# A new order of work inside each attention group, with the causal mask added on VectorE

**Trace summary.** The page is one execution under the profiler, slowest core; times in us unless marked ns, Lnnn a source line. Parts: engine busy times, 40 slices in busy tenths (PEclk is TensorE's granted clock), DMA queues, the critical chain, the costliest instruction groups (busy, mean ns, idle before and its releaser), DMA issues.

```text
span 1767.4 us, 31547 instructions
## 1 busy us (share of the span) xinstructions
PE 1631.2 (92%) x9888; PEld 1352.8 (77%) x9888; DVE 1317.7 (75%) x3520; ACT 1072.8 (61%) x3970; POOL 908.1 (51%) x1253
## 2 busy tenths in 40 slices
PE   4888999999999999899999999989999999999988
PEld 2767777788877887778877788777887788878876
DVE  5778878677777778687776877768778677777755
ACT  2766776656666566656566666756566556666640
POOL 3555556454465455554465454655456454465420
PEclk9999999999999999999999999999999999999998
DMA  3122243022211222112211112112121022211211
GB/s 113 58 95 84 74 150 146 28 72 84 72 61 49 72 72 85 37 49 96 79 54 61 49 72 100 37 57 72 72 85 58 28 72 74 82 49 49 74 47 48
DMA packets 23682, 124.49 MB, mean 70 GB/s; under 512 B 3024, under 2 KB 7520, under 8 KB 10720
## 3 DMA queue, kind: packets, MB, share of 16 engines
q1 hardware_dynamic: 21984, 118.02, 18.7%
q0 software_dynamic: 1536, 4.46, 0.8%
HBM read 105.69 MB, written 16.78 MB: 69 GB/s over the span
## 4 chain that ended last, share of the span: by engine, by line
PE 60%; DVE 16%; POOL 14%; ACT 5%; issue 4%; DMA 0%; SPq 0%; DVEq 0%; POOLq 0%
PE pj L881 8%; PE pj L883 7%; PE pj L882 7%; PE tp L965 6%; PE ov L883 4%; PE ov L882 4%; POOL ropeA L368 3%; PE ov L881 3%; PE tp L945 3%; POOL rms L376 3%; PE sc L883 3%; PE sc L882 3%; PE sc L881 3%; POOL ropeA L385 2%; PE op L881 2%
## 5 line engine op out<-in xcount | busy, mean ns | idle before, releaser
L368 POOL TENSOR_TENSOR ropeA<-ropeA,ropeB 128x384 f32<-128x384 f32 x256 | 259.5, 1014 | 388.5 <-DVE ropeB L643 387.9
L501 ACT ACTIVATE pT<-tp 128x128 fp32r<-128x128 f32 (+3 forms) x512 | 227.5, 444 | 279.2 <-PE tp L965 276.1
L488 ACT ACTIVATE prob<-sc,nbias 128x128 f32<-128x128 f32 (+3 forms) x512 | 271.4, 531 | 198.1 <-DVE nbias L665 192.4
L676 DVE TENSOR_TENSOR pT<-tp,pT 128x128 fp32r<-128x128 f32 (+3 forms) x512 | 248.9, 486 | 158.3 <-ACT pT L501 155.1
L392 POOL TENSOR_SCALAR prob<-prob,rsum 128x128 f32<-128x128 f32 (+3 forms) x384 | 189.6, 497 | 314.7 <-DVE rsum L670 307.7
L665 DVE TENSOR_REDUCE nbias<-sc 128x1 f32<-128x128 f32 (+3 forms) x512 | 239.9, 482 | 87.9 <-PE sc L955 85.7
L965 PE MATMUL tp<-ident_f,prob 128*128 128x128 f32 x1280 | 234.7, 283 | 40.3 <-DVE qkT L656 22.0
L881 PE MATMUL pj<-W,ln1T 128*128 128x512 f32 x512 | 227.1, 444 | 13.6 <-DVE ropeB L643 10.5
L385 POOL TENSOR_TENSOR ropeA<-ropeA,rinv 128x384 f32<-128x384 f32 x256 | 210.9, 844 | 45.9 <-DVE rinv L650 45.2
L965 PEld LDWEIGHTS tp<-ident_f,prob 128*128 128x128 f32 x1280 | 148.4, 141 | 106.7 <-POOL prob L392 51.9
L469 ACT ACTIVATE sq_junk<-pj 128x128 f32<-128x128 f32 x768 | 201.1, 275 | 27.5 <-PE pj L883 25.5
(11 more groups left out here) (120 smaller groups left out, 4143.0 us busy)
## 6 DMA issues: line engine op xcount, KB each, us to landing
W<-w_split SPq DMA_DIRECT2D x58, 1024.0 KB, 4.8
WE<-w_split SPq DMA_DIRECT2D x30, 1024.0 KB, 4.8
w_split<-W SPq DMA_DIRECT2D x8, 1024.0 KB, 6.6
staging<-in_w_slices SPq DMA_DIRECT2D x12, 512.0 KB, 4.4
w_split<-WE SPq DMA_DIRECT2D x4, 1024.0 KB, 5.7
out_h<-h SPq DMA_DIRECT2D x7, 512.0 KB, 3.0
staging<-in_wo SPq DMA_DIRECT2D x4, 512.0 KB, 4.4
emb<-in_table,idx_all POOLq DMA_INDIRECT x32, 3.0
```

What stands on the lines that cost most here:

```text
L368: nc.gpsimd.tensor_tensor(ropeA[:, t], ropeA[:, t], ropeB[:, t], ALU.add)\
L488: nc.scalar.activation(prob[:, u % 4, 0:w], sc[u % 2][:, 0:w], ACT.Exp, bias=nbias[:, u:u + 1], accum_out=rowsum[:, u:u + 1]).then_inc(s_e ...
L501: nc.scalar.activation(pT[:, u // NT, 0, 0:t + 1, t * P:(t + 1) * P], tp[u % 2][:, 0:t + 1, :], copy).then_inc(s_pTh, 1)
L676: nc.vector.tensor_tensor(pT[:, r, 1, 0:t + 1, cols], tp[u % 2][:, 0:t + 1, :], raw(pT[:, r, 0, 0:t + 1, cols]), ALU.subtract)\
```

**Old kernel.**

| what | value |
| --- | --- |
| time, median of three | 1773.13 us (1772.74 to 1781.45) |
| profiled execution, its own time | 1769.23 us |
| its span | 1767.4 us |
| busy, TensorE matmuls | 1631.2 us, 92% |
| busy, VectorE | 1317.7 us, 75% |
| busy, ScalarE | 1072.8 us, 61% |
| busy, GpSimd | 908.1 us, 51% |
| chain of waits that ended last | PE 60%, DVE 16%, POOL 14%, ACT 5%, issue 4% |
| granted TensorE clock, mean | 0.987 |

**Reference program.**

```python
h = take(emb_weight, ids) + 2 * (take(lora_A.T, ids) @ lora_B.T)          # 8 x 512 tokens, D = 256
x = layernorm(h)
q, k, v = x @ wq, x @ wk, x @ wv                                           # 16 query heads, 8 key/value heads of 128
q, k = rope(rms_norm(q) * wq_n), rope(rms_norm(k) * wk_n)
s = q @ k.T / sqrt(128) + causal_mask                                      # 512 x 512 per head
h = h + (softmax(s) @ v) @ wo
x = layernorm(h)
w = softmax(top2(x @ gate.T))
h = h + sum_e w[e] * (x @ expert_w[e].T)                                   # 8 experts, 2 used per token
```

**Change tried.** The mask matmul is gone. VectorE adds the mask while it takes the row maximum, in one operation on two inputs (score and mask) that writes the masked and negated scores back to their bank and gives the negated maximum; the exponential takes scale -1. The value tiles are split one by one straight from the projection's bank, with two buffers of V, where before a raw copy of all four was split at once. The layer norm's subtraction and scaling run on GpSimd, where they ran on VectorE, and the inverse root is made in one power. The banks of the transposes follow two lists, so that they are taken in turn. On all engines the order within a group is new: on TensorE the transpose of the next group's first tile stands inside the first value product, the next group's first score stands ahead of the last probability transpose, and its fourth behind the first part of the second value product; the expert tiles of the last batch are spread anew. The tables at the start are made by fewer, larger operations. The diff, cut to its core:

```diff
+P_BANK = [0, 1, 0, 1, 0, 0, 1, 1]
+Q_BANK = [1, 0, 0, 1]
...
+def expert_tile(n, u):
     b, g = divmod(n, NKV)
-    if b <= 0 or g < EXPERT_G:
+    if n == GROUPS - 1:
+        return {1: (b - 1, 2, 0), 2: (b - 1, 2, 1), 3: (b - 1, 2, 2), 6: (b - 1, 2, 3)}.get(u)
+    if b <= 0 or g < EXPERT_G or u < 4 or b == B - 1 and g >= EXPERT_G + 2:
         return None
-    if b < B - 1:
-        return g - EXPERT_G
-    return {EXPERT_G: 0, EXPERT_G + 1: 1, NKV - 1: 2}.get(g)
+    return b - 1, g - EXPERT_G, u - 4
...
+            def norm_apply(e, rows, pair):
+                pool.wait_ge(s_rstd, 2 * e + pair + 1)
+                for t in (2 * pair, 2 * pair + 1):
+                    nc.gpsimd.tensor_scalar(xn[:, t], rows[:, t], mv[:, t, 0:1], rstd[:, t:t + 1],
+                                            ALU.subtract, ALU.mult).then_inc(s_xn, 1)
...
-            def values_hi(n):
-                act.wait_ge(s_vraw, NT * (n + 1))
-                nc.scalar.activation(V[:, 0], vraw[:], copy).then_inc(s_vh, 1)
+            def values_hi(n, t):
+                if early(n, t):
+                    act.wait_ge(s_rope, NT * n + t + 1)
+                else:
+                    act.wait_ge(s_pj, NT * n + t + 1)
+                wait_past(act, s_pv, REP * (n - 1))
+                nc.scalar.activation(V[:, n % 2, 0, t], pj[t % 2][:, 3 * HD:], copy).then_inc(s_vh, 1)
             def exponential(n, u):
                 act.wait_ge(s_bias, U * n + u + 1)
                 w = (u % NT + 1) * P
                 nc.scalar.activation(prob[:, u % 4, 0:w], sc[u % 2][:, 0:w], ACT.Exp,
-                                     bias=nbias[:, u:u + 1],
+                                     bias=nbias[:, u:u + 1], scale=-1.0,
                                      accum_out=rowsum[:, u:u + 1]).then_inc(s_exp, 1)
...
-            def norm_apply(e, rows, pair):
-                dve.wait_ge(s_std, 2 * e + pair + 1)
-                nc.vector.reciprocal(rstd[:, 2 * pair:2 * pair + 2], std[:, 2 * pair:2 * pair + 2])\
-                    .then_inc(s_rstd, 1)
-                dve.wait_ge(s_rstd, 2 * e + pair + 1)
-                for t in (2 * pair, 2 * pair + 1):
-                    nc.vector.tensor_scalar(xn[:, t], rows[:, t], mv[:, t, 0:1], rstd[:, t:t + 1],
-                                            ALU.subtract, ALU.mult).then_inc(s_xn, 1)
...
-            def values_lo(n):
-                dve.wait_ge(s_vh, n + 1)
-                nc.vector.tensor_tensor(V[:, 1], vraw[:], raw(V[:, 0]), ALU.subtract).then_inc(s_vl, 1)
+            def values_lo(n, t):
+                dve.wait_ge(s_vh, NT * n + t + 1)
+                nc.vector.tensor_tensor(V[:, n % 2, 1, t], pj[t % 2][:, 3 * HD:], raw(V[:, n % 2, 0, t]),
+                                        ALU.subtract).then_inc(s_vl, 1)
             def maximum(n, u):
                 dve.wait_ge(s_score, U * n + u + 1)
-                nc.vector.tensor_reduce(nbias[:, u:u + 1], sc[u % 2][:, 0:(u % NT + 1) * P], AX,
-                                        ALU.max, negate=True).then_inc(s_bias, 1)
+                w = (u % NT + 1) * P
+                nc.vector.tensor_tensor_reduce(
+                    out=sc[u % 2][:, 0:w], in0=sc[u % 2][:, 0:w], in1=mask_w[:, T - w:], scale=-1.0,
+                    scalar=3e38, op0=ALU.add, op1=ALU.min, accum_out=nbias[:, u:u + 1]).then_inc(s_bias, 1)
...
                 for u in range(U):
                     if b > 0 and (g, u) in ROUTE_AT:
                         route(b - 1, ROUTE_AT.index((g, u)))
+                    if u in (2, 4) and turned:
+                        normed_lo(turned[0], turned[2], u // 2 - 1)
+                    if 1 <= u < NT and nxt:
+                        rotate(n + 1, u)
+                    if u < NT and nxt:
+                        values_lo(n + 1, u)
+                    if u in (3, 4) and b + 1 < B and g == LORA_G:
+                        embed(b + 1, u - 3)
+                    if u == 4:
+                        maximum(n, 6)
+                    if u == 5 and nxt:
+                        norm_factors(n + 1, 1)
+                        queries_lo(n + 1, 0)
+                    if u == 5:
+                        inverse_sum(n, 7)
+                    if u == 7 and nxt:
+                        maximum(n + 1, 0)
+                    probs_lo(n, u)
+                    for v in ahead(u):
+                        maximum(n, v)
+                        inverse_sum(n, v)
+                    if u == 2 and nxt:
+                        norm_factors(n + 1, 0)
+                    if u == 4:
+                        maximum(n, 7)
+                        if carry:
+                            add_attention(n - 1, 0)
+                        inverse_sum(n, 6)
                     if u == 5 and pieces:
                         split(pieces[0])
-                    if u == 5:
-                        inverse_sum(n, 7)
-                        probs_lo(n, u)
-                    if u in (2, 4) and turned:
-                        normed_lo(turned[0], turned[2], u // 2 - 1)
-                    if u in (2, 4) and b + 1 < B and g == LORA_G:
-                        embed(b + 1, u // 2 - 1)
-                    for v in ahead(u):
-                        maximum(n, v)
-                    if u < 2 and nxt:
-                        rotate(n + 1, u)
-                    if u == 6 and nxt:
-                        norm_factors(n + 1, 1)
-                    if u == 6 and nxt:
-                        queries_lo(n + 1, 0)
-                        queries_lo(n + 1, 1)
-                    if u != 5:
-                        probs_lo(n, u)
-                    if u == 7 and len(pieces) > 1:
-                        split(pieces[1])
-                    if u == 4 and carry:
-                        add_attention(n - 1, 0)
-                    if u in (2, 3) and nxt:
-                        rotate(n + 1, u)
-                    if u + 2 < 7:
-                        inverse_sum(n, u + 2)
-                    if u == 3 and nxt:
-                        norm_factors(n + 1, 0)
-                    if u in (0, 1) and normed:
-                        norm_stats(normed[0], normed[1], u)
-                    if u in (4, 6) and normed:
-                        norm_apply(normed[0], normed[1], u // 2 - 2)
-                    if chunk is not None and u >= 5:
-                        add_expert(b - 1, chunk, u - 5, 0)
-                        add_expert(b - 1, chunk, u - 5, 1)
-                heads_lo(n, 0)
+                    if u == 5 and normed:
+                        norm_stats(normed[0], normed[1], 0)
+                        norm_stats(normed[0], normed[1], 1)
+                    add_experts(u - 1)
+                    if u == 6:
+                        if carry:
+                            add_attention(n - 1, 1)
+                        heads_lo(n, 0)
+                        if nxt:
+                            queries_lo(n + 1, 1)
+                    if u == 7 and nxt:
+                        inverse_sum(n + 1, 0)
                 if nxt:
-                    maximum(n + 1, 0)
                     maximum(n + 1, 1)
-                if carry:
-                    add_attention(n - 1, 1)
-                if nxt:
-                    inverse_sum(n + 1, 0)
+                    queries_lo(n + 1, 2)
                     inverse_sum(n + 1, 1)
-                    queries_lo(n + 1, 2)
-                if chunk is not None:
-                    add_expert(b - 1, chunk, 3, 0)
-                if nxt:
                     queries_lo(n + 1, 3)
-                if chunk is not None:
-                    add_expert(b - 1, chunk, 3, 1)
+                add_experts(U - 1)
+                if len(pieces) > 1:
+                    split(pieces[1])
+                if n + 2 < GROUPS:
+                    rotate(n + 2, 0)
                 heads_lo(n, 1)
-                if nxt:
-                    values_lo(n + 1)
...
-                           [qkT[:, x, 2, 0:w] for x in range(2)], start=True, stop=False)
-                mm(sc[u % 2][:, t * P:w], ident_b[:], mask_b[:], start=False, stop=True)\
+                           [qkT[:, x, 2, 0:w] for x in range(2)], start=True, stop=True)\
...
-            def value_product(n, r):
-                pe.wait_ge(s_pTl, U * n + NT * (r + 1))
-                if r == 0:
-                    pe.wait_ge(s_vl, n + 1)
-                claim_ov((s_yl, REP * n + r + 1))
-                for kt in range(NT):
-                    last = three_pass(ov[:, kt * P:], [V[:, x, kt] for x in range(2)],
+            def value_product(n, r, tiles):
+                if 0 in tiles:
+                    pe.wait_ge(s_pTl, U * n + NT * (r + 1))
+                    if r == 0:
+                        pe.wait_ge(s_vl, NT * (n + 1))
+                    claim_ov((s_yl, REP * n + r + 1))
+                for kt in tiles:
+                    last = three_pass(ov[:, kt * P:], [V[:, n % 2, x, kt] for x in range(2)],
```

(127 more changed lines are left out.)

152 lines of the change are left out of this document (82 added, 70 removed).

**After the run.** Slower: a run takes 22.1% more time than it did.

The changed kernel takes 2168.48 us (2164.86 to 2176.7, four runs), the kernel before 1777.29 us (1772.74 to 1782.34): ratio 1.2207, 95% interval 1.2148 to 1.2266. It is 391 us slower.

The account below looks back on a forecast made before the run. The prediction took TensorE, busy 92% of the span, to bound the kernel in a group. It counted 40 us for the mask matmuls and about 45 us for waits, together 85 us, giving 1690 us, range 1610 to 1755 us.

Parts of the forecast that it names:

- its waits behind the value product: TensorE waiting per group for GpSimd's probability tile (0.58 us) and VectorE emptying a bank (0.80 us); gain about 45 us.
- 61 us on TensorE of which 40 were counted: Removing 512 mask matmuls at 0.12 us each; about a third was expected only to lengthen waits that end elsewhere.
- The sum of VectorE's work: VectorE's busy time stays near 1330 us: mask maximum at most 20 us more, value rounding some 30 us, layer norm offsetting.
- The danger that it named: New maximum takes twice 0.482 us, VectorE gains 247 us and sets every group's pace, about 1800 us; slower overall got 0.14.
- 85 us: Whole forecast gain on TensorE: 40 us from the removed mask matmuls and about 45 us from the new order.

**Why the prediction was wrong.**

It gave 1690 us, with 1610 to 1755 us as the range and 0.80 for faster. The changed kernel took 2168.48 us, 22% more than the 1777.29 us of the kernel before.

- **The main cause of the loss.** In the first four steps of each group the new order puts VectorE's row maximum behind the work on the next group's tile, in three of them behind its rotation, where it stood ahead of it. This closes a loop: the exponential on ScalarE waits for the maximum; the squares and the rounding of the value tile stand behind the exponential on ScalarE; the rotation on VectorE waits for them; the next maximum stands behind the rotation. The two engines then work in turn: one such step takes 3.94 us on average where it took 2.49, which is 278 us in the 192 steps of this kind, and the exponentials wait 706.0 us for maxima where they waited 192.4. With this one line put back, the changed kernel took 1870.85 us, 298 us less of the 391. With only this order of VectorE's steps brought into the kernel before, that took 2058.38 us (one run) against 1780.88, 277 us more.
- **A second cause, about 68 us.** In the groups with expert work TensorE's projection of the group after next takes a bank in which an expert tile lies until VectorE has added it, and waits up to 2.7 us for that, 75.9 us in all. With those additions moved ahead on VectorE as well, the wait fell to 32.0 us and the time to 1803.25 us. With the projection moved back on TensorE instead, the time fell only to 1851.33 us.
- **The step that failed: that TensorE bounds the groups, and the new order can only act on its waits behind the value product (45 us of gain).** The prediction looked at where TensorE's work was moved, judged VectorE by its sum of work alone (1330 us), and never followed VectorE's and ScalarE's orders against each other; waits that the new order makes stood at nothing in its sum, without a reason. But whether an engine has room depends on what stands in its queue ahead of the operation that others wait for. In place of the 45 us of gain, the new order of VectorE's steps cost 277 to 298 us, and TensorE itself waited 162.9 us for exponentials, a wait absent from the waits before. (The 45 us were also counted for some 35 groups without expert work; the program has 37.)
- **The mask matmul, 61 us on TensorE of which 40 were counted, gave nothing here.** It is gone, but TensorE no longer set the time: with the mask matmuls and the old maximum put back into the changed kernel it took 2145.33 us (one run) against 2168.48. Whether the mask on VectorE pays once both waits are gone was not tried.
- **The sum of VectorE's work was about right.** About 1330 us was forecast, 1349.8 us was measured. The maximum takes 490 ns, as expected (about 0.5 us), but each one is followed by a read of the accumulator of 142 ns, 72.9 us in all, that the prediction did not have; that the sum still came out near is in part because these records overlap with their neighbours. The Trainium skill, "VectorE: DVE Perf Modes", section "Two Vector instructions with no wait between them", says that an operation that also writes out its accumulator is two instructions; the trace agrees, with 512 such reads behind 512 maxima.
- **The danger that it named, a maximum twice as long and VectorE at 1565 us busy, was the right engine with the wrong reason.** VectorE did come to hold the chain of waits (43%), through its order and not through its work: that this danger pointed at VectorE was luck.
- **The rest of the new order brings no 85 us.** With both waits taken out the kernel is still 1.7% slower than before (1803.25 against 1775.20 us). In that kernel the group that holds the router's work and the next batch's embedding takes 33.5 us on average in batches 1 to 6, where it took 29.5 before the change: six times 4.0 us is 24 of the 28 us that are left. TensorE's waits in these six groups come to 22 us where they came to 14, the largest of them (13.5 us) for VectorE to empty the bank of the embedding's product, and its granted clock there is 0.87 on average where it was 0.98; whether those waits are the cause was not tried.

**What to carry to other kernels.**

When work is put in a new order on engines that feed each other, write down for each pair what the first operation of a step on one waits for on the other, and see whether the chain comes back to the same queue within one step; if it does, the step takes the sum of both engines' work in the chain, however low their busy shares are (here 3.94 us in place of 2.49). On the engine that starts a chain (here the maximum), put the operation that another engine waits for ahead of work that nobody waits for yet. And a wait inside such a loop is not a gain to be had: taking 144 us off one wait gave 31 us, and moving the operation that closes the loop gave 298.

**What was not expected of the hardware.**

A wait of TensorE can cost more than its own length. In the changed kernel, after 2.89 us in which it waited for an exponential, its granted clock was 0.50, the lower level of 1.2 GHz, from 1099 to 1101 us, and matmuls with 512 columns started 0.43 us apart; at a clock of 1.00 they start 0.23 us apart (1086.39 to 1086.62). From 1103 us on it was 1.00 again. The mean granted clock was 0.987 before the change, 0.931 after it, 0.962 with the maximum first and 0.976 with the expert additions moved too. That last move took 44 us off TensorE's wait for the additions and 68 us off the time, and in the 24 groups with expert work of batches 1 to 6 the granted clock rose from 0.966 to 1.000 on average; how much of the 68 us the clock gave is not shown. The Trainium skill, "TensorE: Matmul & The Clock Gate", section "What's actually happening", says that the default state is throttled and that activity releases it; the trace agrees as far as it goes, with the fall right behind the wait and the rise while matmuls ran again. How much of the 391 us is this alone was not measured.
